# Moving every other weight block's load, and its store, from SyncE's DMA queue to GpSimd's

### Which function is being tuned?

```python
def weight_quant(w):
    scale = 1.0 / jnp.clip(jnp.mean(jnp.abs(w)), EPS)
    wq = jnp.clip(jnp.round(w * scale), -1.0, 1.0) / scale
    return w + jax.lax.stop_gradient(wq - w)
...
gate = bitlinear(x, w_gate)
up = bitlinear(x, w_up)
intermediate = jax.nn.silu(gate) * up
return h_bitlinear(intermediate, w_down)
```

### What was edited?

In the mean stage the loads of odd blocks are issued by GpSimd instead of SyncE. In the ternary stage GpSimd issues the loads of odd blocks and the stores of even blocks; SyncE keeps the loads of even blocks and the stores of odd blocks. Each kind has a semaphore of its own. Buffers, waits, order of blocks and arithmetic are the same.

```diff
         def wmean_block(src, acc_idx, i, width=None):
...
-            qs = "dq" if par == 0 else "dq2"
+            qs = "dq" if par == 0 else "dg"
+            eng = "sync" if par == 0 else "gpsimd"
             stage = xt[:, 0:wd] if par == 0 else fbuf[:, 0:wd]
-            d_ = r.emit("sync", "dma_start",
+            d_ = r.emit(eng, "dma_start",
                         dict(out=stage.rearrange("p (k c) -> p k c", c=128), in_=src),
...
         def tern_block(src, dst, ws_idx, i, width=None):
...
-            qs = "dq" if par == 0 else "dq2"
-            ss = "dq3" if par == 0 else "dq4"
+            qs = "dq" if par == 0 else "dg"
+            ss = "dg2" if par == 0 else "dq3"
...
-            d_ = r.emit("sync", "dma_start",
+            d_ = r.emit("sync" if par == 0 else "gpsimd", "dma_start",
...
-            tn_store[i] = r.emit("sync", "dma_start",
+            tn_store[i] = r.emit("gpsimd" if par == 0 else "sync", "dma_start",
                                  dict(out=dst, in_=oslot.rearrange("p (k c) -> p k c", c=128)),
                                  waits=[("sv", v_)], inc=(ss, 16))
```

### What did one profiled run look like?

How to read it: one execution, slowest core, us unless ns; L and a number is a source line. 1 busy time by engine, 2 the same in 40 slices (tenths; PEclk the granted TensorE clock), 3 DMA queues, 4 the chain that set the end, 5 groups by cost and what they waited for, 6 DMA issues and landing times.

```text
span 13960.0 us, 81779 instructions; the slowest of 8 cores (13835.6 to 13960.0 us)
## 1 busy us (share of the span) xinstructions
PE 5292.1 (38%) x23765; PEld 2339.2 (17%) x23765; DVE 4462.1 (32%) x7927; ACT 1361.7 (10%) x2661; POOL 133.7 (1%) x135
## 2 busy tenths in 40 slices
PE   1676265564465100000000006606760675068506
PEld 0222122222122000000000002202320232023202
DVE  3111212213200432223333332481248124812581
ACT  2000211111101222200000001100110010001000
POOL 0000000000000000000000000000000000000000
PEclk9766566676677555555555558858885898589758
DMA  1111111111122137754444446404640564056305
GB/s 49 19 15 19 50 14 14 17 16 17 31 40 30 54 112 221 220 143 126 125 125 125 125 126 126 91 0 115 127 85 0 119 128 79 0 127 127 73 2 131
DMA packets 2105928, 1104.26 MB, mean 79 GB/s; under 512 B 1761429, under 2 KB 1892502, under 8 KB 2093206
## 3 DMA queue, kind: packets, MB, share of 16 engines
q1 hardware_dynamic: 1874328, 1040.30, 30.3%
q0 software_dynamic: 231168, 58.73, 4.3%
HBM read 1006.65 MB, written 151.00 MB: 83 GB/s over the span
## 4 chain that ended last, share of the span: by engine, by line
PE 37%; DMA 23%; DVE 21%; issue 11%; ACT 6%; DVEq 1%; SPq 1%; ACTq 0%; POOL 0%; POOLq 0%
PE PA L58 27%; DVE ta L58 8%; PE PB L58 7%; DVE A L58 4%; DMA fbuf<-wup_bc 3%; DMA fbuf<-wgate_bc 3%; DMA fbuf<-wdown_bc 3%; ACT ta L58 2%; DVE cols L58 2%; DVE wsb L58 2%; PE PT L58 2%; ACT A L58 2%; DMA xt<-wgate_bc 2%; DMA xt<-wup_bc 2%; DMA xt<-wdown_bc 2%
## 5 line engine op out<-in xcount | busy, mean ns | idle before, releaser
L58 PE MATMUL PA<-A,wsb 128*128 128x512 bf16 x15360 | 3677.3, 403 | 1534.9 <-DMA wsb<-ternd_s 695.3
L58 PEld LDWEIGHTS PA<-A,wsb 128*128 128x128 bf16 x15360 | 1553.4, 102 | 3627.0 <-issue 2272.7
L58 PE MATMUL PT<-consts,colb 128*1 128x128 bf16 x87 | 23.1, 265 | 2888.5 <-DVE colb L58 2888.5
L58 PE MATMUL PB<-A,wsb 128*128 128x512 bf16 x4096 | 912.5, 381 | 138.5 <-ACT A L58 101.9
L58 DVE TENSOR_REDUCE cols<-xt 128x1 f32<-128x2048 f32 x144 | 329.1, 2286 | 1047.1 <-DMA xt<-wgate_bc 241.3
L58 DVE TENSOR_SCALAR ta<-ta,cols 128x512 f32<-128x512 f32 (+1 forms) x768 | 580.9, 756 | 85.2 <-DVE ta L58 3.7
L58 DVE SCALAR_TENSOR_TENSOR A<-A 128x512 bf16<-128x512 bf16 x768 | 531.3, 692 | 81.9 <-DVE A L58 2.7
L58 PEld LDWEIGHTS PB<-A,wsb 128*128 128x128 bf16 x4096 | 393.5, 98 | 656.3 <-issue 207.5
L58 PEld LDWEIGHTS PT<-consts,colb 128*1 128x1 bf16 x87 | 6.9, 79 | 2902.4 <-issue 2902.4
L58 PE MATMUL PT<-consts,sb 128*128 128x128 bf16 x272 | 29.6, 225 | 1216.6 <-DVE sb L58 1210.0
L58 PE MATMUL PT<-consts,wsb 128*128 128x128 bf16 x768 | 97.1, 305 | 970.9 <-DVE wsb L58 889.8
(11 more groups left out here) (123 smaller groups left out, 4592.2 us busy)
## 6 DMA issues: line engine op xcount, KB each, us to landing
wsb<-terng_s SPq DMA_DIRECT2D x256, 512.0 KB, 4.7
wsb<-ternu_s SPq DMA_DIRECT2D x256, 512.0 KB, 6.4
xt<-x_own SPq DMA_DIRECT2D x32, 1024.0 KB
terng_s<-wsb SPq DMA_DIRECT2D x64, 512.0 KB, 4.0
ternu_s<-wsb SPq DMA_DIRECT2D x64, 512.0 KB, 4.0
ternd_s<-wsb SPq DMA_DIRECT2D x64, 512.0 KB, 4.0
xt<-x_pref SPq DMA_DIRECT2D x16, 1024.0 KB
wsb<-wk_bc POOLq DMA_DIRECT2D x32, 512.0 KB, 8.1
```

Of the source, the lines that this page charges most:

```text
L58: inst = getattr(eng, method)(**kwargs)
```

### How long did it take before?

| | before |
|---|---|
| time, median of 2 runs | 14014.55 us (13960.38 to 14068.71) |
| time of the profiled execution | 13961.52 us |
| span of the slowest core (core 3) | 13960.0 us |
| spans of the 8 cores | 13835.6 to 13960.0 us |
| DMA share and rate, mean stage, 5235 to 5584 us | 0.78, 221 GB/s |
| DMA share and rate, ternary stage, 6631 to 6980 us | 0.48, 125 GB/s |
| VectorE busy in these two stretches of 349 us | 82.28 us, 108.03 us |
| TensorE busy in them | 0 us, 0 us |

### Faster or slower?

Slower: a run takes 2.1% more time than it did.

| | before | after |
|---|---|---|
| time, median | 14000.41 us (10 runs) | 14235.57 us (11 runs) |
| ratio | | 1.0213, 95% interval 1.0152 to 1.0273 |
| time of the profiled execution | 13961.52 us | 14309.91 us |
| mean stage, median of 8 cores (range) | 861.6 us (860.1 to 925.9) | 953.9 us (950.7 to 957.8) |
| ternary stage, median of 8 cores (range) | 2417.7 us (2414.2 to 2420.3) | 2626.2 us (2612.9 to 2630.6) |

The ratio compares only those executions in which no half of the chip was slowed by a lower clock, so it is not the quotient of the two medians, which hold all executions. The change makes the kernel slower, by 213 to 382 us of 14,000 (the interval of the ratio); whether by more than 2% the interval leaves open. The two stages it touches lengthen by 92 and 208 us, 300 us together, about as much as the ratio makes of 14,000 us: 0.0213 x 14,000 = 298.

What follows compares the result with a forecast made beforehand. The prediction took both stages to be bound by their loads, with TensorE idle. About +100 us (ternary) and 0 to +50 us (mean) were summed to about +100 us on 13,980, 0.8%: forecast 14,090 us, range 13,930 to 14,300 us.

Steps and rivals of the forecast that it cites:

- no overlap is gained: Ternary stage: every load still waits behind the store of the block before it, so the serial chain stays.
- the ternary hand-over: Ternary stage, 96 odd blocks: load issue and landing by GpSimd take 9.2 against 8.2 us, about +100 us.
- the mean stage: Mean stage, 96 pairs: odd chain costs -1 to +1 us more per pair, put at 0 to +50 us.
- bad sharing at 1.5 us in each stage plus the hand-over: Both stages: GpSimd's loads share badly with SyncE's, 290 us plus hand-over, about 14,380 us; slower by over 2%, chance 0.13.

### Why was the prediction right in direction and too small?

The forecast was 14,090 us, 0.8% above before, in a range of 13,930 to 14,300 us; the kernel took 14,235.57 us, and the ratio was 1.0213 (1.0152 to 1.0273).

The main cause: GpSimd is a dearer issuer than SyncE, and the change put it into a serial chain. With GpSimd issuing the odd loads and even stores of the ternary stage (which rounds the weights block by block), an odd block waited 10.56 us for its load instead of 8.38; 96 x 2.18 us = 209 us, and the stage grew by 208 (2417.7 to 2626.2 us). The mean stage, which sums absolute values and has no stores, grew from 861.6 to 953.9 us. Together that is 300 us. With ScalarE as the issuer of the same transfers the two stages took 2416.8 and 872.6 us and the ratio was 1.0017 (0.9951 to 1.0083); with GpSimd issuing everything they took 2819.3 and 987.9 us and the ratio was 1.0399 (1.029 to 1.0508). The cost follows the issuer, not the number of queues.

**Right: no overlap is gained.** The prediction said that the split gains no overlap, because in each queue a load still stands behind the store of the block before. So it is. With the even stores returned to SyncE and the odd loads left on GpSimd, no store was in front of the odd loads, and the ternary stage took 1948.1 us instead of 2626.2. Moving the loads alone breaks the chain, and that stage is shorter than before too (2417.7 us); moving the stores with them closed it again.

**Right in mechanism, half in size: the ternary hand-over.** The prediction said +1 us on each odd block, about +100 us; it was +2.18 us and +208 us. It put the odd load's issue at 1.2 us after VectorE's end instead of 0.56. That is GpSimd's issue time of the store (1.15 us) and hardly anything else; it left out that GpSimd begins 0.55 us after VectorE's end where SyncE begins after 0.07, so the load was issued at 1.70 us against 0.65 for SyncE: 1.05 us more, not 0.64. And it put the landing at "about 8 us" instead of 7.6; the median was 8.6 us against 7.5 before (core 4): 1.1 us more, not 0.4. The row it took that from gave 6.1, 8.1 and 8.5 us (least, median and most) for loads with no store of GpSimd's ahead of them. That GpSimd's own store, which lands in 5.2 us where SyncE's lands in 4.1 (medians, core 4), stands ahead was named for the issue, but not priced for the data. With the odd load on GpSimd and the store on SyncE, in the same serial order, the stage took 2469.3 us: the load alone costs 0.55 us a pair, by landing later, and the store in front of it 1.63 us, mostly by the time to issue it. The store was the larger part.

**Undersized: the mean stage.** The prediction put 0 to +50 us; it was +92 us, 0.96 us on each of 96 pairs. Three steps failed. It left out the later start here too: GpSimd issues 0.55 us after ScalarE's end, SyncE did so after 0.13 us (medians, core 4), 0.42 us of the 0.96. It hoped that two queues overlap a little better than one; with ScalarE as the second issuer the stage took 872.6 us against 861.6, so there was nothing to gain. And it read the stage from core 3, where a load landed in about 7.3 us, next to GpSimd's 6.1 to 8.1 us. But core 3 was one of two cores whose mean stage took 922.3 and 925.9 us; on the other six it took 860.1 to 862.8 us, and on core 4 a load landed in 6.6 us (median). GpSimd's landed in 7.0 us there after the change: no worse than 7.3, but worse than 6.6. The view of one core was read as the stage.

**The chances.** The range of 13,930 to 14,300 us held 14,235.57 us, but "within 2%" got 0.82 and "slower by over 2%" 0.13, and the ratio landed on that border. The rival that was named, bad sharing at 1.5 us in each stage plus the hand-over, had the sign right and the reason right in the smaller part only: in the mean stage SyncE's loads were waited for 0.90 us longer beside GpSimd's, but the dearer hand-over of the ternary stage was the bulk, 208 of 300 us.

The Trainium skill states in "DMA: Bandwidth & Descriptors", section "Issuing engines are not separate DMA queues", that transfers from SyncE, ScalarE and GpSimd end on the same 16 DMA engines, and that spreading them over issuers saves only sequencer time. By that rule a second issuer brings little by itself, and the run with ScalarE as the second issuer agrees, at 1.0017; the 1948.1 us with the odd loads alone moved come from another order of issue. The same page of the Trainium skill, section "Latency and other measured facts", gives a first byte after about 0.6 us for transfers issued in hardware and about 1 us for those that GpSimd generates in software. The difference of about 0.4 us, an estimate from that page of the Trainium skill, is of the size of the 0.55 us that the odd load alone cost, and not of the 2.18 us of load and store together; no row here shows the first byte alone.

What stays open: in the mean stage the loads that SyncE issues also became slower beside GpSimd's. VectorE's wait for one of them was 210.7 / 32 = 6.58 us before, 239.4 / 32 = 7.48 us after the change, and 211.1 / 32 = 6.60 us with ScalarE's queue beside SyncE's (waits, core 4, 5200 to 5800 us, in this order):

```profile
DVE cols L58 <- DMA xt<-wup_bc: 210.7, 32, 7.1
```
```profile
DVE cols L58 <- DMA xt<-wup_bc: 239.4, 32, 8.2
```
```profile
DVE cols L58 <- DMA xt<-wup_bc: 211.1, 32, 7.1
```

So it comes with GpSimd's transfers; by which mechanism was not tried. Open, too, is why GpSimd's transfers land later. They did not keep the DMA engines busy longer: in the ternary stage after the change 126.18 MB of them took 22.6% of the engines' time and 127.41 MB of SyncE's 22.4% (DMA view, core 4, 6100 to 8300 us). That view lists them under a software queue, and those of SyncE and ScalarE under hardware queues; issuer and kind of queue go together in every run, so which of the two is dear was not separated.

### What carries over to other kernels?

Before you move a transfer to another queue, write out the order in which each queue issues: a move that breaks a serial chain can be undone by a second one beside it (the stage took 2417.7 us with neither, 1948.1 with the loads moved, 2626.2 with loads and stores moved). On a serial chain the issuer's whole hand-over counts, from the event to the data: when it begins, how long every transfer ahead of yours takes to issue, and the landing with that transfer in front; where the odd loads were off the chain, with the even stores left on SyncE, the block was there before VectorE asked for it, though GpSimd still issued it. And compare a stage on all cores before you price it from the slowest one.

### What did the runs show that was not expected?

GpSimd's issuing and one of VectorE's instructions took longer where they fell together. In the run with the even stores back on SyncE, GpSimd's issue took 1.60 us, against 1.15 us in the rows where VectorE is idle, and the VectorE instruction that began during it, the one that writes bfloat16, took 1.61 us, against 1.23 us. The VectorE instruction that was already running when GpSimd began kept its 1.29 us. The Trainium skill, "SBUF — State Buffer", section "SBUF: two separate sides", says that VectorE, in some of its modes, and GpSimd lock each other out of a shared port pair, and that GpSimd then cannot write its descriptors. The 1.60 and 1.61 us agree with that; the port itself is in no view. In the ternary stage of the changed kernel this cost nothing, since VectorE waits while GpSimd issues.

The mean stage takes some 40 to 60 us more on some neighbouring pairs of cores: 2 and 3 before (922.3 and 925.9 us against 860.1 to 862.8), 0 and 1 with ScalarE's queue (924.3 and 925.1 us against 868.5 to 874.2), none after the change, but 2 and 3 (1008.1 and 1009.3 us) and 6 and 7 (997.4 and 994.1 us) with the even stores back on SyncE, where this stage is the same code (947.7 to 957.3 us on the other four). The pair differs from one profiled execution to the next. No run here tells why.
